# Ordering rotated query and key channels by rotation index, so that a stacked row of all heads is one run

### Which function is being tuned?

```python
qkv = x @ w_qkv                                   # (8, 256 tokens, 3 * 256)
q, k, v = qkv split, 16 heads x 16 channels
rotate_half(x) = concatenate([-x[..., 8:], x[..., :8]], -1)
q = q * cos + rotate_half(q) * sin                # cos, sin: (token, channel)
k = k * cos + rotate_half(k) * sin
scores = einsum('bhqd,bhkd->bhqk', q, k) * 16 ** -0.5
probs = softmax(where(causal, -inf, scores))
out = einsum('bhqk,bhkd->bhqd', probs, v) @ w_out
```

### What was edited?

The columns of the query and key weights are permuted so that a channel of the rotated halves is numbered by rotation index first and head second; the cosine and sine tables follow. In the scratch buffer a row of all heads and tokens, 16 x 256 values of two bytes, is then one run of 8 KB in place of 16 runs of 512 bytes, and both halves of the rotation follow each other, so one transfer of 16 rows takes the place of two transfers of 8 rows. The wait counts six transfers where it counted twelve. Arithmetic, buffers, number of bytes and the order of steps are as before.

```diff
-                        for j in range(2):
-                            src = scratch[p, part, qk * 2 + j].rearrange("(h d) t -> d h t", h=L1H)
-                            r0 = n * L1D + j * 8
-                            sp.dma_start(dst[p][r0:r0 + 8], src).then_inc(stacked[p], 16)
+                        src = scratch[p, part, qk * 2:qk * 2 + 2].rearrange("j (d h) t -> (j d) (h t)", h=L1H)
+                        sp.dma_start(dst[p][n * L1D:(n + 1) * L1D].rearrange("r h t -> r (h t)"), src)\
+                            .then_inc(stacked[p], 16)
...
-                    pe.wait_ge(stacked[p], (c // 2 + 1) * 12 * 16)
+                    pe.wait_ge(stacked[p], (c // 2 + 1) * 6 * 16)
...
-    ang = np.tile((np.arange(TOK, dtype=np.float32)[None, :] * inv[:, None]).astype(np.float64), (L1H, 1))
+    ang = np.repeat((np.arange(TOK, dtype=np.float32)[None, :] * inv[:, None]).astype(np.float64), L1H, axis=0)
...
-    order = lambda m: m.reshape(C, L1H, 2, 8).transpose(0, 2, 1, 3).reshape(C, C)
+    order = lambda m: m.reshape(C, L1H, 2, 8).transpose(0, 2, 3, 1).reshape(C, C)
```

### What does the profiler show before the change?

How to read it: one execution, slowest core, us unless ns; L and a number is a source line. 1 busy time by engine, 2 the same in 40 slices (tenths; PEclk the granted TensorE clock), 3 DMA queues, 4 the chain that set the end, 5 groups by cost and what they waited for, 6 DMA issues and landing times.

```text
span 760.2 us, 20332 instructions
## 1 busy us (share of the span) xinstructions
PE 636.6 (84%) x8800; PEld 534.5 (70%) x8800; DVE 467.9 (62%) x1032; ACT 348.4 (46%) x548; POOL 242.2 (32%) x260
## 2 busy tenths in 40 slices
PE   5757989999989998736986758898989898988867
PEld 4647878888878787525774546687878787867755
DVE  2676767877867677133453624486868686747445
ACT  4453546374645542128873225355444535352610
POOL 1000121303030210025692425273736353533430
PEclk9859999999999999875996967699999999989988
DMA  7203001011010000011313040413232231400000
GB/s 271 78 2 125 16 3 52 9 47 54 2 40 3 2 3 2 1 55 28 84 34 37 28 42 28 44 35 50 43 44 51 35 59 27 77 9 16 2 15 15
DMA packets 28409, 29.78 MB, mean 39 GB/s; under 512 B 1952, under 2 KB 22688, under 8 KB 28192
## 3 DMA queue, kind: packets, MB, share of 16 engines
q1 hardware_dynamic: 28320, 28.49, 16.7%
HBM read 22.19 MB, written 6.29 MB: 37 GB/s over the span
## 4 chain that ended last, share of the span: by engine, by line
PE 33%; DVE 8%; ACT 5%; DMA 4%; POOL 3%; issue 2%; SPq 1%; DVEq 0%; POOLq 0%; ACTq 0%
PE ps L201 18%; PE ps L1076 3%; PE ps L1124 3%; DMA ks<-rope_scratch 3%; PE ps L1102 2%; DVE mx L1392 2%; PE ps L1105 2%; PE ps L987 2%; PE ps L1079 1%; PE ps L1108 1%; POOL hl L1298 1%; ACT wide L1212 1%; DVE acc L1482 1%; SPq L971 1%; DVE st L1334 1%
## 5 line engine op out<-in xcount | busy, mean ns | idle before, releaser
L1312 POOL TENSOR_TENSOR e2l<-prob,e2h 128x1536 f16<-128x1536 f32 x32 | 98.7, 3100 | 25.9 <-ACT e2h L1247 25.9
L1392 DVE TENSOR_REDUCE mx<-ps 128x2 f32<-128x512 f32 (+1 forms) x96 | 65.4, 681 | 35.4 <-PE ps L1079 35.4
L508 PE MATMUL ps<-yh,wconvh 128*128 128x256 f16 x288 | 81.9, 284 | 5.4 <-POOL yl L665 5.4
L201 PE MATMUL ps<-secondh,ch_moe 128*128 128x256 f16 (+1 forms) x320 | 83.0, 267 | 3.3 <-DVE cl_moe L1345 3.0
L665 POOL TENSOR_TENSOR yl<-y,yh 128x128 f16<-128x128 f32 x32 | 13.1, 444 | 221.8 <-ACT yh L614 221.8
L201 PE MATMUL ps<-secondh,cl_moe 128*128 128x256 f16 (+1 forms) x320 | 83.3, 267 | 0.0
L201 PE MATMUL ps<-secondl,ch_moe 128*128 128x256 f16 (+1 forms) x320 | 83.3, 267 | 0.0
L508 PE MATMUL ps<-yh,wconvl 128*128 128x256 f16 x288 | 81.9, 285 | 0.0
L508 PE MATMUL ps<-yl,wconvh 128*128 128x256 f16 x288 | 81.6, 283 | 0.0
L1241 ACT ACTIVATE prob<-ps 128x1536 f32<-128x1536 f32 x32 | 46.5, 1452 | 62.6 <-PE ps L1108 62.6
L1482 DVE SCALAR_TENSOR_TENSOR acc<-ps,gate,acc 128x256 f32<-128x256 f32 x112 | 49.0, 479 | 22.2 <-PE ps L201 22.2
(11 more groups left out here) (221 smaller groups left out, 2089.3 us busy)
## 6 DMA issues: line engine op xcount, KB each, us to landing
weights_stage<-in_second SPq DMA_DIRECT2D x6, 684.0 KB, 4.5
qs<-rope_scratch SPq DMA_DIRECT2D x48, 64.0 KB
ks<-rope_scratch SPq DMA_DIRECT2D x48, 64.0 KB
weights_stage<-in_wconv SPq DMA_DIRECT2D x6, 384.0 KB, 4.2
xw<-in_xw SPq DMA_DIRECT2D x8, 256.0 KB, 2.8
xc<-in_xc SPq DMA_DIRECT2D x8, 256.0 KB, 2.8
rope_scratch<-rh SPq DMA_DIRECT2D x8, 256.0 KB, 2.3
rope_scratch<-rl SPq DMA_DIRECT2D x8, 256.0 KB, 2.3
```

The source lines that it names most:

```text
L201: last = nc.tensor.matmul(out_ap, lhs[x], rhs[w], start=done == 0, stop=done == n - 1)
L508: last = nc.tensor.matmul(bank(p, 2 + oh)[:, 0:TOK], w["wconv"][:, c0:c0 + P], im[:, h, dy:dy + HW, dx:dx + HW], start=(tap, h, n) == (0, ...
L1312: nc.gpsimd.tensor_tensor(el[n % 2][:], prob[n % 2][:], eh[n % 2][:], ALU.subtract).then_inc(e2_lo, 1)
L1392: nc.vector.tensor_reduce(mx[c % 2][:, q0 // P, h0:h0 + len(heads)], bank(1, 1).rearrange("p (h m) -> p h m", m=keys), op=ALU.max, axis=AX ...
```

### What were the times without the change?

| what | value |
|---|---|
| median of three runs | 757.57 us |
| profiled execution's own time | 762.04 us |
| its span | 760.2 us |
| TensorE busy | 636.6 us (84%) |
| VectorE / ScalarE / GpSimd busy | 467.9 / 348.4 / 242.2 us |
| mean granted TensorE clock | 0.908 |
| share of the chain that ended last: TensorE | 33% |
| share of the chain: transfers into the key rows (`ks<-rope_scratch`) | 3% |
| stacked-row transfers | 96 (48 for queries, 48 for keys), 64 KB each |

### What was expected?

The prediction took the chain through TensorE to end last, with key rows holding it up only at images 0 and 1. Gains of 5.5 + 1.4 + 1 = 7.9 us gave 749.7 us, range 745.5 to 754.0 us.

### Faster or slower?

Change in run time: -1.1%.

The changed kernel takes 748.42 us (median of 7 runs, 743.19 to 749.44) against 757.04 us before on the same chip (7 runs, 752.82 to 761.73). The ratio is 0.9888, 95% interval 0.9858 to 0.9918: faster by 1.1%, 8.6 us. Single executions of the kernel before lie up to 9 us apart in these runs. The profiled one of before (762.04 us) is a long one, longer than all seven, and the one of after (747.19 us) an ordinary one, so the two traces differ by 14.8 us of span, more than the medians do. The traces show where time went; how much is told by the medians.

A forecast was written before the change was run, and what follows sets the result against it.

The forecast's parts named there:

- The step on the path: Before the first scores of images 0 and 1, TensorE idles 4.77 and 5.50 us for key rows; later images gain nothing.
- The step on the cause: Transfers of stacked rows: 8 KB runs replace 512 bytes, and six issues of about 0.35 us go, 2.1 us of queue time.
- The landing itself: Image 1's rows: estimated 6 us to land, near 443.6 us, before TensorE finishes the preceding scores; all 5.50 us go.
- the zero rows: Four earlier transfers of 256 KB of zeros in 8 KB rows: 1 MB in under 8 us, used to estimate the landing.
- Its way to the other side: Few DMA engines serve a transfer's 16 runs, or TensorE's clock stays low one more image period: 764 us; slower 0.04.
- Image 0: First scores of image 0: gain 0.55 + 0.8 = 1.4 us, not 4.77, as TensorE then needs GpSimd's low part.
- The clock: After each idle stretch the granted clock falls; a shorter wait gives back perhaps 1 us, an estimate.
- The sum: Whole kernel: 5.5 for image 1, 1.4 for image 0, 1 for the clock, 7.9 us, so 749.7 us.

### Why was the prediction right, and where its steps failed?

**The main cause.** The change made the kernel faster because a transfer of stacked rows has 16 rows where it had 8. That raises the rate at which the rows arrive: from 67 to 105 GB/s with twelve transfers of 64 KB, and from 60 to 119 GB/s (runs of 512 bytes) or 72 to 131 GB/s (runs of 8 KB) with six transfers of 16 rows in place of twelve of 8. So the rows of image 1 have landed 8.1 us after the first issue and not 14.6 us. TensorE was ready for them about 9 us after the first issue. The two waits on TensorE's path, 4.77 us at image 0 and 5.50 us at image 1, fall to nothing, and the kernel goes from 757.04 to 748.42 us. With twelve transfers of 64 KB in runs of 512 bytes, as before the change in number and run length but cut as 16 rows of 8 heads, the kernel took 747.94 us; cut as 8 rows of 16 heads it took 755.97 us, ratio 1.0007 (0.9969 to 1.0046) to before. Both had the new channel order, so the order is not the cause.

The Trainium skill, page "DMA: Bandwidth & Descriptors", section "Why a DMA increments its semaphore by 16 and not by 1", says that a transfer runs on the largest number of DMA engines, up to 16, that divides the slowest dimension of both its sides. By that rule 8 rows use 8 engines and 16 rows use 16. The traces agree: each transfer of 8 rows ends in 8 packets of 4 bytes and each of 16 rows in 16, and with runs of 8 KB 8 packets were in flight for 71% of image 1's transfer time with 8 rows, 16 packets for 65% of it with 16 rows. They do not show the engines one by one. The busy share of the 16 engines tells this less well: it was 0.63 and 0.49 with 8 rows and 1.18 and 1.03 with six transfers of 16 rows, but 0.55 with twelve of 16 rows, where the issues set the pace.

**The step on the path was right.** The prediction put the gain on the two waits before the first scores of images 0 and 1 and said that later images gain nothing. Both waits are gone. From the write of image 0's rotated rows to the scratch buffer to the store of its result, the five kernels with 16 rows took 110.4 to 111.9 us and the three with 8 rows 120.1 to 127.4 us, and the distance between the stores of neighbouring images is 35.8 us in the traces of before and after. The prediction let all 5.50 us at image 1 go; 1.10 us of it came back, as the step behind these scores now waits that long for ScalarE.

**The step on the cause was wrong.** The prediction took the new speed of the rows from their length, 8 KB in place of 512 bytes, and from six issues saved, 2.1 us. With runs of 8 KB and still twelve transfers of 8 rows the kernel took 750.39 us, ratio 0.9943 to before and so about half of the gain, and kept waits of 3.65 and 3.53 us. With runs of 512 bytes and six transfers of 16 rows it took 745.68 us with 0.32 us of wait, as fast as the change within their intervals. Saved issues are not needed: the twelve issues of 16 rows with 8 heads took 6.6 us, longer than the 4.8 us of before, and the gain was there. Long runs do bring the landing forward (14.6 to 12.0 us after the first issue with 8 rows, 9.4 to 8.1 us with 16), but with 16 rows that comes too early to matter. The landing itself was mis-sized: the prediction took three quarters of the time of 1 MB of zero rows, 6 us after the first issue, and it came after 8.1 us. That was still soon enough, by luck in the choice of rows: the zero rows came in transfers of 32 rows of 8 KB, so they too had more than 8 rows, though the prediction took them for their length. The forecast held because the same edit that made the runs long also gave a transfer 16 rows, which the prediction did not reckon with. Its way to the other side, a transfer served by few DMA engines, was nearer to the cause, but it was the kernel before whose transfers were split in 8 parts.

**Image 0 was mis-sized.** The prediction gave it 1.4 us, since the TensorE work behind its first scores was taken to need a low part that GpSimd ends at 411.58 us. In the trace after, that work starts at 408.08 us, while GpSimd begins this low part at 409.90 us: the work reads the low part of the image before, ready since 401.2 us. The order of the slots, and not the nearest writer in time, tells which result a step needs. The first scores of image 0 came 5.7 us earlier, counted from the write of its rotated rows: the 4.77 us of wait, and 0.9 us that TensorE took less for the work ahead of them. The 0.9 us are not shown to be the change's: up to the first scores' wait this stretch took 13.6 to 14.3 us in the traces with 16 rows and 13.7 to 14.9 us in those with 8.

**The clock was mis-sized.** The prediction gave it 1 us. From image 1's first scores to the store of image 0 the time shortened by 4.4 us in the traces. By stretches (length, then busy time and instructions of TensorE's matmuls, its weight loads and the other engines; the granted clock stands third from the end), this part was, before and then after:

```profile
452.22:520.24 68.02, 62.30 (x715) 49.52 (x715) 39.42 (x93) 28.35 (x28) 32.36 (x16) 0.81 0.24 37
```

```profile
440.85:504.51 63.66, 56.73 (x716) 46.34 (x714) 39.44 (x93) 31.28 (x30) 34.80 (x16) 0.89 0.21 43
```

The mean granted clock rises from 0.81 to 0.89, more time at 2.4 GHz and less at 1.2 GHz, and TensorE does the same work in 5.6 us less of busy time; 1.2 us comes back as idle time, 1.10 us of it the wait for ScalarE. Before, this part begins behind an idle stretch of 5.50 us with matmuls at the lower rate. How much of it belongs to the change is not shown: with long runs and 8 rows, behind an idle stretch of 3.53 us, the same part took 64.6 us, only 0.9 us more than after. Behind the store of image 0, 0.9 us is lost again, with a clock of 0.94 where it was 0.95.

**The sum.** The terms were 5.5 + 1.4 + 1 = 7.9 us; the medians differ by 8.6 us. In the two profiled executions the same terms come to 5.5 for image 1, 5.7 for image 0, and 5.7 for the clock and the rest, less 0.9 behind the store of image 0 and 1.2 for a later start, 14.8 us of span. So two terms were too small by the traces, and that the total still fits the medians is luck: the profiled execution of before was 5 us longer than its median. Why executions of the kernel before differ by up to 11 us on one chip stays open; no run was made on it. In the traces of all eight kernels the part behind the store of image 0 alone took between 235.4 and 242.6 us, with no order by shape.

### What carries over to other kernels?

Before reckoning a transfer by its bytes or its run length, look at how many rows its slowest dimension has: cutting the same 64 KB as 16 rows in place of 8 was worth the whole gain here. A landing does not scale with the bytes alone: three quarters of the zero rows' time was 6 us, and the rows took 8.1 us. A transfer is worth speeding up only to the moment when its reader is ready, here about 9 us after the first issue. To see what a step waits for, follow the order of the steps on its engine and which image they work on, not the write that ended last before it.

### What did the runs show of the hardware that was not expected?

Transfers of 8 rows kept 16 DMA engines busy 0.49 to 0.63 with twelve of them issued back to back. The next transfer did not fill the other half: with 8 rows of 8 KB, 8 packets were in flight for 71% of the time, though all twelve transfers had been issued after 4.3 of the 12.0 us to the landing. The time to issue a transfer depends on its shape, in medians: 0.30 us for 8 rows of one run, 0.32 us for 8 rows of 16 runs, 0.42 us for 16 rows of one run, 0.43 us for 16 rows of 8 spaced runs, 0.61 us for 16 rows of 16 spaced runs and 0.65 us for 8 rows of 16 spaced runs. Why the issue of 8 rows of 16 runs doubles with the new order and spacing is not known. Issues can set the pace themselves: twelve of 16 rows took 6.6 of the 9.0 us to the landing.
